# Three instead of two of eight convolution tiles through ScalarE and GpSimd, in the first three parts of each batch

### Which function is being tuned?

```python
def _short_conv(x, w):
    cs = w.shape[-1]                                  # 4
    t = x.shape[1]                                    # 256 tokens
    xp = jnp.pad(x, ((0, 0), (cs - 1, 0), (0, 0)))
    y = sum((xp[:, i:i + t, :] * w[:, i] for i in range(cs)))
    return jax.nn.silu(y)
...
q = _short_conv(x @ Wq, conv_q).reshape(b, t, h, d)
k = _short_conv(x @ Wk, conv_k).reshape(b, t, nh, h, d).transpose(0, 1, 3, 2, 4)
v = _short_conv(x @ Wv, conv_v).reshape(b, t, nh, h, dv).transpose(0, 1, 3, 2, 4)
```

### What does the change do?

In parts 0 to 2 tile 5, the second of bank 2, joins tiles 6 and 7: ScalarE makes three products of it as well, behind those of 6 and 7, and GpSimd's three additions cover three tiles, 768 columns, instead of two. VectorE keeps five tiles. Before tile 5, ScalarE waits until VectorE has finished tile 4, which is in the same bank; TensorE waits for bank 2 until ScalarE's products are done. Parts 3 to 6 stay as they were; the counts that are waited for are summed by a function.

```diff
-POOL_TILES = 2
-TAPS = ADDS * (H - POOL_TILES)
+MOST_TILES = 3
...
-        tap = lay([(POOL_TILES, T)] * (CONV - 1), [state_all, 0])
+        taps_for = {tiles: lay([(tiles, T)] * (CONV - 1), [state_all, 0]) for tiles in (2, 3)}
...
+        def pool_tiles(n):
+            return MOST_TILES if n < NHH else 2
+
+        def added(n, q):
+            return 1 if q == BANKS - 2 and pool_tiles(n) == MOST_TILES else 2
+
+        def taps_until(b, n, places):
+            sizes = lambda m: [ADDS * added(m, q) for q in sorted(range(BANKS - 1), key=lambda q: tap_place(m, q))]
+            whole = [sum(sizes(m)) for m in range(PARTS - 1)]
+            return b * sum(whole) + sum(whole[:n]) + sum(sizes(n)[:places])
...
# GpSimd, part
-                o = co[:, bass.ds(n * H + H - POOL_TILES, POOL_TILES), :]
+                tap, tiles = taps_for[pool_tiles(n)], pool_tiles(n)
+                o = co[:, bass.ds(n * H + H - tiles, tiles), :]
...
# ScalarE, taps
-                for j in range(POOL_TILES):
-                    i = n * H + H - POOL_TILES + j
+                for tile in (6, 7, 5)[:tiles]:
+                    j = tile - (H - tiles)
+                    if tile == 5:
+                        act.wait_ge(s["tap_v"], taps_until(b, n, tap_place(n, 2) + 1))
+                    i, src = n * H + tile, bank[proj_bank(b, n, tile // 2)][:].rearrange("p (j t) -> p j t", t=T)
                     for k in range(CONV - 1):
                         late_by = CONV - 1 - k
-                        ins = A(tap[k][:, j, late_by:], src[:, j, 0:T - late_by], ACT.Copy, scale=conv_w[:, i, k:k + 1])
+                        ins = A(tap[k][:, j, late_by:], src[:, tile % 2, 0:T - late_by], ACT.Copy, scale=conv_w[:, i, k:k + 1])
...
# TensorE, conv_done
-                    pe.wait_ge(s["tap_v"], TAPS * ((PARTS - 1) * b + n) + 2 * ADDS * (tap_place(n, q) + 1))
-                else:
+                    pe.wait_ge(s["tap_v"], taps_until(b, n, tap_place(n, q) + 1))
+                if q == BANKS - 1 or added(n, q) == 1:
                     pe.wait_ge(s["prod_a"], (PARTS - 1) * b + n + 1)
...
# VectorE, part
+                    at = taps_until(b, n, tap_place(n, q))
                     for k in range(ADDS):
-                        for j in range(2):
+                        for j in range(added(n, q)):
                             tile, late_by = n * H + 2 * q + j, CONV - 1 - k
                             if k > 0:
-                                v.wait_ge(s["tap_v"], at + 2 * ADDS * tap_place(n, q) + 2 * (k - 1) + j + 1)
+                                v.wait_ge(s["tap_v"], at + added(n, q) * (k - 1) + j + 1)
```

### Where does the old version spend its time?

One profiled execution on the slowest core, in us unless ns is written; L12 is line 12 of the kernel. 1 busy time (PEld: TensorE's weight loads), 2 busy tenths in 40 slices (PEclk: granted clock), 3 DMA queues, 4 the chain that ended last, 5 costly groups with the idle time before them and its releaser, 6 DMA issues.

```text
span 535.3 us, 20069 instructions; the slowest of 8 cores (523.5 to 535.3 us)
## 1 busy us (share of the span) xinstructions
PE 490.1 (92%) x8402; PEld 418.5 (78%) x8402; DVE 402.5 (75%) x1161; ACT 351.3 (66%) x956; POOL 267.8 (50%) x305
## 2 busy tenths in 40 slices
PE   7999998999999999989989999999998988779895
PEld 6877777888888878877868788888887867567773
DVE  0889986688888865486998678787886547698775
ACT  1977875487776756549668658676775563777741
POOL 1465797466688521144667956578662532000020
PEclk8999998799999999999989899899999998888999
DMA  7359402000000020036421000000001500000000
GB/s 221 119 175 235 169 1 102 4 4 4 4 4 4 2 82 10 0 129 187 154 84 67 2 4 4 4 4 4 5 4 51 188 1 2 0 1 0 1 21 20
DMA packets 7337, 27.82 MB, mean 52 GB/s; under 512 B 764, under 2 KB 3024, under 8 KB 4944
## 3 DMA queue, kind: packets, MB, share of 16 engines
q1 hardware_dynamic: 7056, 26.43, 15.1%
q10 hardware_dynamic: 192, 0.12, 0.1%
HBM read 24.99 MB, written 1.55 MB: 50 GB/s over the span
## 4 chain that ended last, share of the span: by engine, by line
PE 60%; DVE 19%; issue 11%; ACT 7%; POOL 2%; DMA 1%; SPq 0%; POOLq 0%; DVEq 0%; ACTq 0%
PE bank L1221 10%; DVE co L1907 10%; PE bank L1409 6%; PE bank L1461 5%; PE bank L1319 5%; PE bank L1418 5%; PE bank L1352 5%; PE bank L1443 3%; PE bank L1453 2%; PE bank L1267 2%; PE bank L1431 2%; PE bank L1362 2%; ACT state_all L744 2%; PE bank L1302 2%; ACT r_and_v L839 2%
## 5 line engine op out<-in xcount | busy, mean ns | idle before, releaser
L1221 PE MATMUL bank<-xT,w_part 128*128 128x256 f32 x512 | 120.3, 390 | 7.6 <-DVE co L1907 5.1
L1221 PEld LDWEIGHTS bank<-xT,w_part 128*128 128x128 f32 x512 | 97.4, 194 | 24.0 <-issue 6.5
L1907 DVE SCALAR_TENSOR_TENSOR co<-bank,first_table,co 128x253 f32<-128x253 f32 (+2 forms) x252 | 100.1, 471 | 20.0 <-ACT co L731 20.0
L731 ACT ACTIVATE co<-bank,first_table 128x256 f32<-128x256 f32 x112 | 46.0, 483 | 23.8 <-PE bank L1221 23.7
L826 ACT ACTIVATE desk<-bank 96x256 f16<-96x256 f32 x64 | 24.0, 375 | 49.8 <-PE bank L1352 49.8
L1976 DVE STREAM_TRANSPOSE desk<-desk 96x256 f16<-96x256 f16 x64 | 28.2, 441 | 27.1 <-ACT desk L826 27.0
L444 POOL TENSOR_TENSOR state_all<-state_all 128x512 f32<-128x512 f32 x14 | 17.8, 1273 | 50.7 <-ACT state_all L744 50.7
L525 POOL TENSOR_TENSOR r_and_v<-space,ones 32x256 f32<-32x256 f32 x48 | 34.6, 720 | 12.0 <-PE bank L1409 6.9
L1352 PE MATMUL bank<-desk 32*32 32x64 f16 (+1 forms) x1920 | 32.5, 184 | 5.9 <-DVE desk L1984 3.5
L1409 PE MATMUL bank<-state_all,r_and_v 128*128 128x128 f32 x256 | 36.2, 287 | 1.6 <-DVE state_all L1954 1.2
L1954 DVE SCALAR_TENSOR_TENSOR state_all<-bank,e_in,r_and_v 128x128 f32<-128x128 f32 x128 | 35.1, 335 | 2.7 <-PE bank L1461 2.7
(11 more groups left out here) (311 smaller groups left out, 1248.6 us busy)
## 6 DMA issues: line engine op xcount, KB each, us to landing
w_part<-in_w_parts SPq DMA_DIRECT2D x17, 1024.0 KB, 5.2
w_part<-in_w_parts SPq DMA_DIRECT2D x4, 256.0 KB, 7.1
w_o<-in_w_o SPq DMA_DIRECT2D x1, 1024.0 KB, 8.8
xT<-in_xT SPq DMA_DIRECT2D x2, 256.0 KB, 4.1
xwk<-in_xwk SPq DMA_DIRECT2D x1, 512.0 KB, 5.8
xwq<-in_xwq SPq DMA_DIRECT2D x1, 512.0 KB, 7.1
x_tok<-in_x SPq DMA_DIRECT2D x2, 256.0 KB, 8.6
xwo<-in_xwo SPq DMA_DIRECT2D x1, 512.0 KB, 5.6
```

What stands on the lines that cost most here:

```text
L731: ins = A(co[:, i, :], src[:, j, :], ACT.Copy, scale=conv_w[:, i, CONV - 1:CONV])
L1221: ins = MM(bank[proj_bank(b, n, q)][:, T * j:T * j + T], w_bank[e][:, q, k, DH * j:DH * j + DH], xT[:, k, :], start=(k == 0), stop=(k == K ...
L1907: v.scalar_tensor_tensor(o, src[:, j, 0:T - late_by], conv_w[:, tile, k:k + 1], o, ALU.mult, ALU.add).then_inc(s["tap_v"], 1)
```

### How long did it take before?

| | before |
|---|---|
| median of three runs (lowest to highest) | 551.86 us (538.41 to 572.48) |
| the profiled execution's own time | 537.13 us |
| its span (slowest core) | 535.3 us |
| TensorE matmul busy | 490.1 us (92%) |
| VectorE busy | 402.5 us (75%) |
| ScalarE busy | 351.3 us (66%) |
| GpSimd busy | 267.8 us (50%) |
| chain that ended last, by engine | TensorE 60%, VectorE 19%, issue 11%, ScalarE 7% |
| VectorE's taps (252 operations) | 100.1 us, 471 ns each; idle before them 20.0 us, until ScalarE's raw tiles |
| ScalarE's products (84) | 32.0 us, 493 ns each |
| mean granted TensorE clock, dies 0 and 1 | 0.968, 0.976 |

### Faster or slower?

The edit cost 3.8% of the run time.

The changed kernel takes 559.78 us (median; 553.27 to 597.96) against 549.8 us (533.57 to 572.48) for runs of the kernel before beside it. Both medians hold runs in which the cores of one die were clocked lower; without them the ratio is 1.0379 (95% interval 1.0247 to 1.051): slower by 3.8%, some 20 us. The profiled executions took 537.13 us before and 559.73 us after.

What follows compares the result with a forecast made beforehand. Where the change acts, the prediction took VectorE to look like the limit, but with its backlog waiting behind ScalarE's products. About 5 us (first batch) and 2 us (second) on 537.1 us gave 544 us, range 536 to 555.

Steps and rivals of the forecast that it cites:

- the relief is lost in waits for ScalarE: Parts 0 to 2: VectorE's saving, at most 1.18 us a part, lies before its waits for ScalarE's raw tiles and vanishes.
- The products' price: ScalarE, parts 0 to 2: three more products at 0.36 us each put 1.1 us a part before VectorE's raw tiles.
- The wait for VectorE in the second part: First batch: ScalarE's new tile waits for VectorE's neighbouring tile; products end about 29.0 instead of 25.2 us, 3.8 us later.
- The strongest way to the other side: VectorE's backlog alone ends these stretches, ScalarE has slack: six times 0.8 us off, 532 us; no separate chance given.
- GpSimd's wider additions I hold to be off the path.: GpSimd's three additions, widened to three tiles in parts 0 to 2, were held to add nothing to the time.
- the second batch's 2 us: Second batch: VectorE already idles 2.32 us for ScalarE's raw tiles; two times 1.1 us of products add about 2 us.
- first batch, put at 5 us: First batch's convolution stretch: 3.8 us by the second part's products plus 1.1 us in the third, about 5 us.

### Why was the prediction wrong?

The prediction said 544 us, slower by 1.3%, in 536 to 555 us; measured was a ratio of 1.0379, a median of 559.78 us.

**The main cause.** In the first three parts the order is set by ScalarE: VectorE's later taps wait for raw tiles that ScalarE makes only behind its products. Work taken from VectorE there is worth nothing (with that relief alone the ratio was 0.9997, 0.9961 to 1.0032), while the products given to ScalarE, and in two places the work given to GpSimd, land on the chain. Over the heads of both batches (from a batch's narrow matmuls to its decay activations) and the convolutions behind them the changed kernel lost 16.4 us. Of these, 7.1 us remain with the three products a part alone (that kernel took 1.0121 times the time of before), 4.8 us go when GpSimd's additions are narrow again, and 4.8 us when ScalarE no longer waits for VectorE in front of the moved tile (nor TensorE for the products); together 16.7, so the three nearly add up. Within these, about 4.3 us are matmuls at a lower TensorE clock behind lengthened waits, 1.7 us in the first batch (median core) and 2.6 us in the second (slowest core).

**What held.** That the relief is lost in waits for ScalarE was right: VectorE's idle time in front of its taps grew from 20.0 to 36.0 us. The products' price was right in the first batch, 1.1 us a part: with them alone the first head and the stretch behind it grew by 1.1 us each. The wait for VectorE in the second part was forecast and came: ScalarE stood 2.35 us in front of the moved tile. The strongest way to the other side, six times 0.8 us saved, is refuted by the run with relief alone.

**What failed: "GpSimd's wider additions I hold to be off the path."** The term was put at nothing without a reason; measured it is 4.8 us of the 16.4, and with the width alone, without the products, the kernel took 1.0118 times the time of before. The additions lie on the path in two places. In the first batch VectorE's four tiny copies of the packed decays took 2.22 instead of 0.70 us, while a 768-column addition of 1.81 us ran on GpSimd; with narrow additions they took 0.70 us. As the operation in front of them took 0.75 instead of 1.17 us, 1.1 us of this are added, and the first batch's head is 1.1 us shorter with narrow additions on the cores whose decay matmuls kept nearly the full clock. In the second batch the root of a layer norm stands behind the additions in GpSimd's order, and TensorE behind the root: it waited 1.72 us before, 4.40 us after, 2.79 us with narrow additions. The trace of the kernel before already had the first place in small: VectorE's decay operation took 1.17 us under a 1.28 us addition, where an operation of the same shape took 0.21 us while GpSimd stood. The page "SBUF — State Buffer" of the Trainium skill, section "Who interferes with whom", says that VectorE in a two-port mode, which copies can enter, contends with GpSimd, and that whichever issues first holds the shared pair of ports for the whole instruction while the other is blocked; also that a VectorE operation with two SBUF inputs contends with a GpSimd operation that reads SBUF. The trace agrees, since the copies go on at 25.38 us, 0.04 us after the addition ended; which mode they ran in it does not show.

**What else failed: the second batch's 2 us, and no term for the TensorE clock.** The second batch was summed as two parts' products, 2.2 us; with the products alone it lost 3.7 us in its head and 1.2 us behind it, in the whole change 6.2 and 1.1. Missing were the first part's products, which push GpSimd's root by 1.07 us, and the TensorE clock. From the end of TensorE's wait for that root to the next 24 projections TensorE needed 237.28 - 231.61 = 5.7 us before and 256.18 - 247.94 = 8.2 us after, for the same matmuls: after 4.40 us of idling the granted clock of this stretch was 0.67, part of it at the 1.2 GHz level, against 1.00. Of the 6.2 us that is 2.6; the longer wait is 2.7, and about 1 is left for the second part's products. In the first batch, put at 5 us, 9.1 us were lost, 6.6 us with narrow additions. There the decay matmuls and the 16 projections behind them took 6.5 us on the median core instead of 4.8, with a granted clock of 0.83 against 1.00 from 20 to 40 us on the slowest core; without ScalarE's wait for VectorE, and with narrow additions, seven of the eight cores were at 4.8 us again.

**What stays open.** About 4 us of the 20 lie in the recurrence (157.5 against 154.7 us) and in what follows the second batch's convolutions (243.1 against 241.9 us), where nothing was changed. Cores of the kernel before spread from 151.6 to 159.6 us in the recurrence; no run tells whether its share is this spread or a lower clock carried along.

### What carries over to other kernels?

Before work is moved off the busiest engine, look at what ends its idle time in that very stage: if that is the engine that will take the work, the move can lengthen the chain by its full price and save nothing, as here. An engine with idle time may still be in front of something: list what else it does in order behind the new work, such as one small operation that another engine waits for. And a short wait added to TensorE can cost its own length again, when the matmuls behind it come at the lower clock: 2.7 us of added wait cost 2.6 us more here.

### What had not been expected of the hardware

- Four VectorE copies of 32x16 values took 2.22 us under a GpSimd addition of 1.81 us on quite other data, 0.70 us otherwise.
- After a wait of 4.40 us eight projections took 3.62 us, after 1.72 us of waiting 1.89 us; after 2.79 us they took 2.82 us, between the two, in a window with a granted clock of 0.78. "TensorE: Matmul & The Clock Gate" of the Trainium skill, section "What's actually happening", says that the lower clock is the default state and that activity lifts it; the granted clocks of 0.67 behind the long wait and 1.00 behind the short one agree.
